# x loaded from SyncE's queue, the inverse in place, a smaller convolution, and work moved across stage borders in a convolution-attention-experts kernel

## The chip, the cores and the metric

One core of one Trainium2 chip. The metric is device time in microseconds (us), the median of several executions; the profile shows one execution. The engines: TensorE (PE; its weight loads PEld), VectorE (DVE), ScalarE (ACT), GpSimd (POOL) and SyncE (SP, which only issues transfers). All arithmetic is in f32.

## The reference, cut to what matters

Input x is 32 images of 16 x 16 positions with 128 channels. Three blocks follow one another, each with a residual:

```python
x = x + window_attention(group_norm(x))        # 8x8 windows, 16 heads of 8, bias and mask
t = x.reshape(32, 256, 128)
t = t + L1_attn(layer_norm(t))                 # below
t = t + L1_ffn(layer_norm(t))                  # 8 experts, 2 for each token

def L1_attn(x):                                # 8 heads of 16, M = 64 landmarks, l = 4
    h = layer_norm(x) * ln_w + ln_b
    q, k, v = split(h @ w_qkv)
    q_l, k_l = means of q, k over groups of 4 tokens
    attn1, attn2, attn3 = softmax(q k_l'), softmax(q_l k_l'), softmax(q_l k')
    attn2_inv = six rounds of z = z/4 (13 I - az (15 I - az (7 I - az)))
    out = attn1 @ attn2_inv @ (attn3 @ v)
    out = out + conv(v, w_res)                 # 33 taps along the tokens, one filter a head
    return x + out @ w_out + b_out

def L1_ffn(x):
    logits = x @ Wg + bg
    top 2 of 8 experts, softmax over the two
    for each chosen expert: (silu(x W1a + b1a) * (x W1g + b1g)) W2 + b2
    weighted sum of the two
```

## The kernel before

*window_attention* (lines 46 to 544). 16 steps of two images; a step has four units of two windows. TensorE's program (L277 to L302) works on several units at once: scores of unit n (L217), the transposes of the outputs of unit n-3 (L245) and of the probabilities of n-2 (L226), projections for the next step (q L189, k L193, v L202), the values of n-2 (L239) and the output projection of n-3 (L250). For step k+2 it transposes x at the end of the first unit (L170), takes the group means at the end of the second (L176) and the group variances near the start of the third (L183). VectorE adds the bias (L334), takes row maxima (L340), scales outputs (L347) and adds the residual (L353); POOL subtracts the maximum (L525) and makes the residual base x + bias (L511); ScalarE copies transposed outputs (L437) and probabilities (L431), takes exponentials and applies the norm.
x is loaded by ScalarE's queue (load_x, L122 to L126): at the first unit of step k, ahead of that unit's copies, ScalarE issues the load for step k+2, into the buffer of step k. So it waits until x of step k is transposed (xT_ready) and its residual base is made on POOL (xb_ready). SyncE issues the constants and then in each step 16 small copies that spread k over heads (spread_k, L128 to L135), once ScalarE has written k; the scores of the next step wait for them. Three engines and SyncE run the steps through schedule (L108), which puts 10 of the 16 into a hardware loop.

*norm_stats* (L549) turns row statistics into mean and reciprocal deviation, on VectorE with one square root on ScalarE; it is called for layer norm 1 and, as a stage of its own between two barriers, for layer norm 2.

*landmarks* (L619 to L968). A pipeline over the 32 images: projections, landmark means, attn2, attn3 and attn3 @ v. VectorE and POOL end it with the scaling constants of the inverse. SyncE loads the rows "hank" of the filters early.

*value_conv* (L973 to L1013). The convolution along 256 tokens as products with Toeplitz matrices: for each head, TensorE makes three 128 x 128 blocks (L987) from a reversal matrix and hank, ScalarE copies them to SBUF (L1003), and four products (two output halves by two input halves, 128 x 128 weights over 512 columns of images and channels, L995) give the result, which ScalarE (L1007) and VectorE (L1013) write back over v. A filter has 33 taps, so a block beside the diagonal is zero but for a corner.

*pinv_apply* (L1018 to L1159). Four groups of eight images (slots), six rounds each. At a group's start VectorE copies for each slot y = attn3 @ v into wy (L1133) and attn2 into am (L1134, a multiplication by 1); TensorE transposes am (L1091), ScalarE copies that (L1116), TensorE makes the Gram products (L1084), ScalarE scales them into wy (L1119), and the rounds begin with the squares (L1064). At the group's end TensorE applies am (L1076) and VectorE writes the eight results (L1150).

*attend* (L1164) is the last attention; it is not touched.

*experts* (L1358). Tokens are in four chunks of 8, 20, 24 and 12 tiles of 128. For a chunk ScalarE normalises rows (L1617), TensorE transposes them (L1532) and makes the logits (L1541), VectorE ranks the experts (compare to choose, L1687 to L1734), TensorE counts the chosen (counts, L1549 and L1550), VectorE turns counts into slots (place, L1747 to L1775) and POOL's queue scatters the rows into sorted order (L1850). Sorted tiles of 256 tokens then pass through their expert (transposes L1557, L1565, L1569, L1579), 92 in all, and POOL gathers the results (L1858). At the start TensorE's list is: transposes and logits of chunk 0, transposes and logits of all of chunk 1, then the counts of 0 and of 1. ScalarE takes the exponential of chunk 0's gap after all of chunk 1's rows.

Of the kernel before, what the change touches and what calls it, by code (L numbers as in the profile page):

```python
# [12 lines left out]
P = 128  # L13
# [32 lines left out]
def window_attention(nc, a, keep):  # L46
# [5 lines left out]
    with ExitStack() as ctx:  # L52
# [69 lines left out]
        def load_x(act, k, par):  # L122
            at_least(act, s["xT_ready"], k - 1)
            at_least(act, s["xb_ready"], k - 1)
            act.dma_start(x_in[par][:, :, :], a["x"][bass.ds(4 * k * P, 4 * P), :].rearrange("(a p) c -> p a c", p=P)
                         ).then_inc(s[f"x_loaded{par}"], 16)  # L126
# [126 lines left out]
        def _(pe):  # L253
# [23 lines left out]
            for n in range(N + 3):  # L277
# [187 lines left out]
        def _(act):  # L465
            load_x(act, 0, 0)
            load_x(act, 1, 1)
# [151 lines left out]
def landmarks(nc, a, keep):  # L619

    LKEYS = TOK + LM
    with ExitStack() as ctx:
# [33 lines left out]
        YC, CC = LKEYS, LKEYS + LM  # L656
        block = ctx.enter_context(nc.Block())

# [42 lines left out]
        def _(pe):  # L701
# [71 lines left out]
            for n in TICKS:  # L773
# [15 lines left out]
                if live(n + 3):  # L789
                    transpose_h(n + 3)  # L790

# [91 lines left out]
        def _(act):  # L883
# [31 lines left out]
            for n in TICKS:  # L915
# [8 lines left out]
                if live(n):  # L924
                    exp(n, 0)
                    exp(n, 1)

# [45 lines left out]
def value_conv(nc, keep):  # L973

    with ExitStack() as ctx:
        s = Sems(nc, ctx, "vc")
        hank, rev = keep["hank"], keep["rev"]
        toep = ctx.enter_context(nc.sbuf_tensor("vc_toep", [P, LH, 3, P], F32))
# [5 lines left out]
        def _(pe):  # L984
            for h in range(LH):
                at_least(pe, s["toep_done"], h - 3)
                pe.matmul(conv_ps[h % 4 // 2][h % 2][:, :, :].rearrange("p n d -> p (n d)")[:, 0:3 * P], rev[:, :], hank[:, h, :],  # L987
                          start=True, stop=True).then_inc(s["toep_ready"], 1)
            pe.wait_ge(s["toep_done"], LH)
            for h in range(LH):  # L990
# [969 lines left out]
```

## Time and profile before

| | us |
|---|---|
| median of 3 runs (1480.25 to 1483.78) | 1483.55 |
| the profiled execution | 1483.54 |
| its span, first to last instruction | 1481.8 |

The stages in the span, from the timeline: window attention to 403, layer norm 1 and landmarks to 616, convolution 617 to 655, inverse 656 to 940, last attention to 1076, layer norm 2 to 1081, experts to the end. In a row of the timeline stand the start, the duration, the engine, the line, the operation, output and inputs, the count of equal instructions merged, and in brackets how long the engine stood before it and for whom. A q behind an engine's name marks what its queue issues. A granted clock of 1.00 is 2.4 GHz on TensorE, 0.50 is 1.2 GHz.

### The profile page before, as it was taken

Reading aid. Unit: us, or ns where it says so; the run is one execution under the profiler, and the core shown is the slowest. Engines: PE = TensorE matmul, PEld = TensorE weight load, DVE = VectorE, ACT = ScalarE, POOL = GpSimd, SP = SyncE. Lnnn points to the kernel's source line nnn. Section 1 sums busy time; section 2 is a strip of 40 time slices with the busy share of each in tenths; the row PEclk is TensorE's granted clock in tenths of the full one; section 3 lists DMA queues with packets and bytes.
Section 4 is the critical chain, followed back from the end, with each engine's and each line's share of the span. In section 5 each row is a group of like instructions: output and inputs, shape, how many; then the busy total and the mean of one; then the engine's idle time right before and its main releaser. Section 6 shows DMA issues by size and latency. Waiting matters only on the chain. (4 is left out here: it accounts for less than half of the span.)

```text
span 1481.8 us, 45417 instructions
## 1 busy us (share of the span) xinstructions
PE 1257.4 (85%) x17502; PEld 1039.1 (70%) x17502; DVE 922.6 (62%) x2366; ACT 819.3 (55%) x1984; POOL 748.9 (51%) x856
## 2 busy tenths in 40 slices
PE   5889898899769999788999999699954889999960
PEld 3566666666558888548898989688853788988950
DVE  2666666677637676226877878699843646555552
ACT  1465655556448888424464545356644766666630
POOL 2343344434387776005564747222217767774575
PEclk9999999999879999799998989799956999999985
DMA  3100000000020000029000000111042334555552
GB/s 44 28 25 23 24 22 26 27 23 20 5 67 27 24 27 24 8 73 257 3 4 3 4 3 4 32 36 37 20 117 79 105 118 131 160 153 142 137 137 62
DMA packets 144593, 83.69 MB, mean 56 GB/s; under 512 B 39248, under 2 KB 139024, under 8 KB 144400
## 3 DMA queue, kind: packets, MB, share of 16 engines
q1 hardware_dynamic: 127760, 59.96, 14.9%
q0 software_dynamic: 8192, 16.79, 3.6%
q10 hardware_dynamic: 8448, 4.20, 1.0%
q8 instruction: 141, 2.31, 0.6%
q14 instruction: 52, 0.43, 0.1%
HBM read 35.82 MB, written 40.89 MB: 52 GB/s over the span
## 5 line engine op out<-in xcount | busy, mean ns | idle before, releaser
L1159 POOL TENSOR_TENSOR pi_base<-pi_wy,pi_lin 128x320 f32<-128x320 f32 x192 | 159.2, 868 | 158.4 <-ACT pi_lin L1124 158.4
L525 POOL TENSOR_TENSOR wa_sc<-wa_sc,wa_mx 128x1024 f32<-128x1024 f32 x64 | 121.7, 1902 | 203.8 <-DVE wa_mx L340 203.8
L1850 POOL DMA_INDIRECT x_sorted<-moe_vn,moe_idx x128 | 131.0, 1024 | 78.3 <-DVE moe_idx L1775 39.9
L1797 DVE SCALAR_TENSOR_TENSOR moe_act<-moe_g,moe_ws,moe_sil 128x256 f32<-128x256 f32 x184 | 80.5, 479 | 125.8 <-ACT moe_sil L1636 123.9
L1858 POOL DMA_INDIRECT moe_gb<-y_sorted,moe_idx x128 | 121.8, 951 | 67.0 <-issue 33.5
L1123 ACT ACTIVATE pi_w<-pi_ps 128x256 f32<-128x256 f32 x192 | 87.2, 454 | 87.9 <-PE pi_ps L1064 87.9
L1139 DVE SCALAR_TENSOR_TENSOR pi_cub<-pi_ps,pi_wy 128x320 f32<-128x320 f32 x192 | 94.4, 492 | 64.0 <-ACT pi_lin L1124 45.1
L1064 PE MATMUL pi_ps<-pi_wy 64*64 64x80 f32 x3072 | 112.5, 230 | 5.2 <-issue 5.2
L334 DVE TENSOR_TENSOR wa_sc<-wa_s,wa_bm 128x512 f32<-128x512 f32 x128 | 82.3, 685 | 53.8 <-PE wa_s L217 53.8
L1070 PE MATMUL pi_ps<-pi_cub,pi_w 64*64 64x80 f32 x3072 | 113.3, 231 | 2.6 <-issue 2.6
L1064 PEld LDWEIGHTS pi_ps<-pi_wy 64*64 64x64 f32 x3072 | 109.7, 134 | 5.7 <-issue 5.6
L1070 PEld LDWEIGHTS pi_ps<-pi_cub,pi_w 64*64 64x64 f32 x3072 | 110.5, 135 | 2.9 <-issue 2.9
L1579 PEld LDWEIGHTS moe_y<-moe_ws,moe_act 128*128 128x128 f32 x736 | 96.6, 193 | 22.0 <-DVE moe_act L1797 17.8
L1579 PE MATMUL moe_y<-moe_ws,moe_act 128*128 128x128 f32 x736 | 98.6, 277 | 14.7 <-DVE moe_yo L1804 14.7
L1124 ACT ACTIVATE pi_lin<-pi_ps 128x320 f32<-128x320 f32 x192 | 99.3, 517 | 0.0
L1565 PE MATMUL moe_a<-moe_xT,moe_ws 128*128 128x256 f32 x368 | 96.9, 386 | 1.4 <-ACT moe_ws L1646 1.4
L239 PEld LDWEIGHTS wa_o<-wa_vx,wa_pT 128*64 128x64 f32 x2048 | 67.7, 138 | 42.2 <-ACT wa_onT L437 30.1
L1569 PE MATMUL moe_g<-moe_xT,moe_ws 128*128 128x256 f32 x368 | 95.1, 381 | 0.0
L239 PE MATMUL wa_o<-wa_vx,wa_pT 128*64 128x18 f32 x2048 | 70.1, 211 | 26.7 <-ACT wa_pT L431 26.6
L1646 ACT ACTIVATE moe_ws<-moe_w_all 128x772 f32 x92 | 78.0, 847 | 23.4 <-issue 23.4
L1144 DVE SCALAR_TENSOR_TENSOR pi_wy<-pi_base,pi_ps 128x320 f32<-128x320 f32 x192 | 81.2, 482 | 5.5 <-PE pi_ps L1070 4.4
L437 ACT ACTIVATE wa_onT<-wa_o 128x128 f32<-128x128 f32 x64 | 17.8, 278 | 115.6 <-PE wa_o L245 83.7
(230 smaller groups left out, 3103.4 us busy)
## 6 DMA issues: line engine op xcount, KB each, us to landing
moe_xr<-x_sorted SPq DMA_DIRECT2D x92, 128.0 KB, 2.6
y_sorted<-moe_yo SPq DMA_DIRECT2D x92, 128.0 KB
wa_x_in<-in_x ACTq DMA_DIRECT2D x16, 256.0 KB, 2.7
wa_kx<-wa_kT SPq DMA_DIRECT2D x256, 16.0 KB
q_scratch<-lm_qs SPq DMA_DIRECT2D x32, 128.0 KB, 1.7
at_qT<-q_scratch SPq DMA_DIRECT2D x32, 128.0 KB, 2.1
out<-keep_t SPq DMA_DIRECT2D x32, 128.0 KB
x_sorted<-pi_zeros SPq DMA_DIRECT2D x2, 1984.0 KB
```

Source lines behind the costliest of these rows:

```text
L239: m = pe.matmul(o_ps[64 * w:64 * w + 64, c:c + 2 * (HD + 1)], pT[u % 2][:, j, 64 * w:64 * w + 64], vx[k % 2][:, 2 * u + w, j, :, :], start ...
L525: pool.tensor_tensor(sc[u][:, :, :], sc[u][:, :, :], mx[u][:, :].unsqueeze(2).to_broadcast([P, HEADS, E]), ALU.subtract).then_inc(s["sub_d ...
L1064: m = pe.matmul(prod(i, WID)[r, j, :], wy[i][r, j, 0:LM], wy[i][r, j, :], start=True, stop=True)
L1070: m = pe.matmul(prod(i, WID)[r, j, :], w2[i][r, j, :], cub[i][r, j, :], start=True, stop=True)
L1124: act.activation(flat(lin[i]), bank[i][:, 0:LP * WID], ACT.Copy, scale=15.0 / 13.0).then_inc(s[f"lin_done{i}"], 1)
L1139: dve.scalar_tensor_tensor(out=flat(cub[i]), in0=bank[i][:, 0:LP * WID], scalar=-1.0 / 7.0, in1=flat(wy[i]), op0=ALU.mult, op1=ALU.add).th ...
L1159: pool.tensor_tensor(base[i][:, :, :], wy[i][:, :, :], lin[i][:, :, :], ALU.subtract).then_inc(s[f"base_done{i}"], 1)
L1565: m = pe.matmul(a_ps[i % 2][:, f, :], ws[i % WS][:, P * f:P * f + P], xT[i % 2][:, :], start=True, stop=True)
L1569: m = pe.matmul(g_ps[i % 2][:, f, :], ws[i % WS][:, DFF + P * f:DFF + P * f + P], xT[i % 2][:, :], start=True, stop=True)
L1579: m = pe.matmul(y_ps[:, P * b:P * b + P], act_in[i % 2][:, f, P * b:P * b + P], ws[i % WS][:, 2 * DFF + P * f:2 * DFF + P * f + P], start= ...
L1850: pool.indirect_dma_start(out=x_sorted[c][:, :], out_offset=bass.IndirectOffsetOnAxis(ap=idx[:, k, FIRST[c] + T:FIRST[c] + T + 1], axis=0) ...
L1858: pool.indirect_dma_start(out=gb[n % GB][:, :], out_offset=None, in_=y_sorted[c][:, :], in_offset=bass.IndirectOffsetOnAxis(ap=idx[:, k, F ...
```

## The change

x is loaded by SyncE, whose steps are written out without the loop: in the prologue behind three constants, in a step ahead of the copies of k. The group variance stands behind the transposes of its unit. The Toeplitz blocks are made at the end of the landmark stage's lists, in its PSUM banks, and kept. In the convolution the two products on the diagonal are each split into two halves of the output rows (64 columns of weights), and the two beside it are cut to a corner of 32 rows by 64 columns. In the inverse, TensorE reads attn2 where it lies; the next group's y is copied slot by slot behind each result. The arithmetic of layer norm 2 stands at the start of VectorE's and ScalarE's lists in the expert stage. The counts of chunk 0 stand behind the first logits of chunk 1, and its exponential behind the third group of chunk 1's rows.

```diff
@@ window_attention
-        def load_x(act, k, par):
...
+        def load_x(sp, k, par):
+            at_least(sp, s["xT_ready"], k - 1)
+            at_least(sp, s["xb_ready"], k - 1)
+            sp.dma_start(x_in[par][:, :, :], ...)
...
             sp.dma_start(ident[:, :], a["ident"]).then_inc(s["c_loaded"], 16)
+            load_x(sp, 0, 0)
+            load_x(sp, 1, 1)
...
             def step(sp, k, par, a2, a1):
+                if a1:
+                    load_x(sp, k + 2, par)
                 if a2:
                     spread_k(sp, k + 1, par ^ 1)
-            schedule(sp, step)
+            for k in range(STEPS):
+                step(sp, k, k % 2, k + 1 < STEPS, k + 2 < STEPS)
...
-                if k + 2 < STEPS and u == 2:
-                    group_var(pe, k + 2, n - 3)
                 if n >= 3:
                     transpose_o(pe, n - 3)
                 if 0 <= n - 2 < N:
                     transpose_p(pe, n - 2)
+                if k + 2 < STEPS and u == 2:
+                    group_var(pe, k + 2, n - 3)
...
-                    if a1 and u == 0:
-                        load_x(act, k + 2, par)
@@ landmarks
+        def toep_bank(h):
+            return (vq_ps, kc_ps, sim_ps[:, 0, :], sim_ps[:, 1, :])[h % 4][:, 0:3 * P]
...
+            pe.wait_ge(s["t_loaded"], 16 * (1 + LH))
+            pe.wait_ge(s["v_done"], IMGS)
+            pe.wait_ge(s["q_done"], IMGS)
+            pe.wait_ge(s["col_done"], IMGS)
+            pe.wait_ge(s["pair_done"], LP * IMGS)
+            for h in range(LH):
+                at_least(pe, s["toep_done"], h - 3)
+                pe.matmul(toep_bank(h), rev[:, :], hank[:, h, :], start=True, stop=True).then_inc(s["toep_ready"], 1)
...
+            for h in range(LH):
+                act.wait_ge(s["toep_ready"], h + 1)
+                act.activation(toep[:, h, :, :]..., toep_bank(h), ACT.Copy).then_inc(s["toep_done"], 1)
@@ value_conv
-            pe.wait_ge(s["toep_done"], LH)
             for h in range(LH):
...
                 for c_out in range(2):
-                    for c_in in range(2):
-                        m = pe.matmul(conv_ps[h % 2][c_out][:, :, :], toep[:, h, 1 - c_in + c_out, :], v[:, :, c_in, h, :],
-                                      start=(c_in == 0), stop=(c_in == 1))
+                    for half in range(2):
+                        out = slice(64 * half, 64 * half + 64)
+                        pe.matmul(conv_ps[h % 2][c_out][out, :, :], toep[:, h, 1, out], v[:, :, c_out, h, :], start=True, stop=(half == c_out))
+                for c_out in range(2):
+                    rows, out = (slice(96, 128), slice(0, 64)) if c_out else (slice(0, 32), slice(64, 128))
+                    m = pe.matmul(conv_ps[h % 2][c_out][out, :, :], toep[rows, h, 2 * c_out, out], v[rows, :, 1 - c_out, h, :], start=False, stop=True)
                 m.then_inc(s["conv_ready"], 1)
@@ pinv_apply
-                    pe.wait_ge(s[f"am_ready{i}"], g + 1)
+                    at_least(pe, s[f"z_out{i}"], 2 * g)
                     for b in range(2):
-                        m = pe.transpose(bank[i][:, P * b:P * b + P], am[i][:, 2 * b:2 * b + 2, :]..., ident[:, :])
+                        m = pe.transpose(bank[i][:, P * b:P * b + P], own(g, i)[:, 2 * b:2 * b + 2, :]..., ident[:, :])
...
                         if r == 0:
                             pe.wait_ge(s[f"wy_ready{i ^ 1}"], 7 * g + 1)
+                            pe.wait_ge(s[f"y_in{i}"], 2 * (g + 1))
...
+            def take_y(n, i):
+                for hh in range(2):
+                    dve.tensor_copy(wy[i][HALF[hh], :, LM:WID], own_block(y_all, n, hh)[HALF[hh]]).then_inc(s[f"y_in{i}"], 1)
+
+            for i in range(SLOTS):
+                take_y(i, i)
             for g in range(IMGS // SLOTS):
-                for i in range(SLOTS):
-                    n = SLOTS * g + i
-                    for hh in range(2):
-                        dve.tensor_copy(wy[i][HALF[hh], :, LM:WID], own_block(y_all, n, hh)[HALF[hh]]).then_inc(s["y_in"], 1)
-                    dve.tensor_scalar(am[i]..., a_all[:, n * LP * LM:(n + 1) * LP * LM], 1.0, None, ALU.mult).then_inc(s[f"am_ready{i}"], 1)
...
+                    if g + 1 < IMGS // SLOTS:
+                        take_y(n + SLOTS, i)
@@ experts
             for g in range(groups(1)):
                 logits(1, g)
+                if g == 0:
+                    counts(0)
                 if g + 2 < groups(1):
                     transpose_rows(1, g + 2)
-            counts(0)
             counts(1)
...
+            act.wait_ge(s["arg"], 1)
+            act.activation(root[:, :], arg[:, :], ACT.Sqrt).then_inc(s["root"], 1)
...
                 if g >= 1:
                     copy_rows(1, g - 1)
+                if g == 2:
+                    exp(0)
             copy_rows(1, groups(1) - 1)
-            exp(0)
             exp(1)
...
+            dve.tensor_tensor(mean[:, :], halves[:, :, 0, 1], halves[:, :, 1, 1], ALU.add).then_inc(s["sums"], 1)
...
+            dve.tensor_tensor(rstd[:, :], guess[:, :], fix[:, :], ALU.mult).then_inc(s["rstd"], 1)
...
             dve.scalar_tensor_tensor(out=nmr[:, :], in0=mean[:, :], ...).then_inc(s["nmr_ready"], 1)
@@ conv_attn_moe
+                keep["toep"] = conv.enter_context(nc.sbuf_tensor("keep_toep", [P, LH, 3, P], F32))
...
-        norm_stats(nc, keep, "ln2", 1e-5, False)
         experts(nc, a, keep)
```

## Rows read from the trace of the kernel before

**Rows 1.** Stretches: us, busy and (x) of PE, PEld, DVE, ACT, POOL, clock, DMA.
```profile
57.95:356.72 298.77, 265.60 (x3277) 185.47 (x3276) 198.99 (x455) 173.02 (x339) 125.90 (x92) 0.95 0.09 24
290.80:312.78 21.98, 19.42 (x253) 13.70 (x252) 15.37 (x35) 13.27 (x27) 9.68 (x8) 1.00 0.09 25
211.18:218.44 7.26, 6.58 (x75) 5.25 (x71) 4.24 (x12) 3.14 (x6) 2.75 (x3) 0.76 0.09 21
303.10:308.76 5.66, 4.97 (x72) 3.80 (x72) 4.39 (x14) 3.06 (x7) 2.03 (x2) 1.00 0.09 22
356.72:375.87 19.15, 18.06 (x241) 12.21 (x241) 14.48 (x31) 13.31 (x26) 9.66 (x6) 1.00 0.06 16
```

**Rows 2.** Timeline of a first unit; the last row is section 6 of the page.
```profile
292.38 1.27 POOL L511 TENSOR_TENSOR wa_xb<-wa_x_in,wa_b_out 128x512 f32<-128x512 f32 x1
...
294.50 0.28 ACT L437 ACTIVATE wa_onT<-wa_o 128x128 f32<-128x128 f32 x1 [2.47 <-POOL wa_xb L511]
295.42 1.11 PE L239 MATMUL wa_o<-wa_vx,wa_pT 128*64 128x18 f32 x32 [1.53 <-ACT wa_pT L431]
297.64 0.60 PE L170 MATMUL wa_xT<-keep_ident,wa_x_in 128*128 128x128 f32 x4
298.18 1.09 PE L217 MATMUL wa_s<-wa_kx,wa_qT 64*64 64x512 f32 x8
wa_x_in<-in_x ACTq DMA_DIRECT2D x16, 256.0 KB, 2.7
```

**Rows 3.** Timeline of a third unit.
```profile
304.24 0.29 DVE L347 TENSOR_TENSOR wa_on<-wa_o,wa_rec 128x128 f32<-128x128 f32 x1
304.88 0.58 PE L183 MATMUL wa_y<-wa_gsq,wa_gavg 128*128 128x2 f32 x4 [0.69 <-DVE keep_t L353]
305.31 0.31 PE L245 MATMUL wa_o<-keep_ident,wa_on 128*128 128x128 f32 x1
```

**Rows 4.** Timeline: the Toeplitz products.
```profile
617.32 7.61 PE L987 MATMUL vc_ps<-keep_hank,keep_rev 128*128 128x384 f32 x16 [2.87 <-PEq L41]
```

**Rows 5.** Timeline: the end of one group of the inverse, the next one's start.
```profile
729.81 5.01 DVE L1150 TENSOR_SCALAR keep_y<-pi_ps,keep_crinv 64x64 f32<-64x64 f32 x16
734.85 0.41 DVE L1133 COPY pi_wy<-keep_y 64x64 f32<-64x64 f32 x2
740.75 3.69 PE L1084 MATMUL pi_ps<-pi_at 64*64 64x64 f32 x128
```

**Rows 6.** Timeline of the expert stage's start.
```profile
1081.48 0.23 DVE L1818 SCALAR_TENSOR_TENSOR moe_nmr<-keep_mean,keep_rstd 128x64 f32<-128x64 f32 x1 [0.77 <-PEq L41]
1094.40 0.17 DVE L1734 TENSOR_TENSOR moe_gap<-moe_top 128x8 f32<-128x8 f32 x1
1102.94 0.29 DVE L1747 TENSOR_TENSOR_SCAN moe_incl<-moe_seg,moe_rt 128x64 f32<-128x64 f32 x1 [8.38 <-PE moe_rt L1550]
1106.20 1.31 POOL L1850 DMA_INDIRECT x_sorted<-moe_vn,moe_idx  x1 [32.73 <-DVE moe_idx L1775]
1120.83 0.18 DVE L1775 CAST moe_idx<-moe_slot 128x40 uint32<-128x40 f32 x1
```

**Rows 7.** Timeline of the prologue.
```profile
4.50 0.43 SPq L148 DMA_DIRECT2D keep_nhalf<-in_nhalf  x1
8.03 0.23 DVE L370 COPY wa_b_vx<-wa_b_v 128x128 f32<-128x128 f32 x1 [3.85 <-DMA keep_nhalf<-in_nhalf]
```

**Rows 8.** Timeline, PE: first scores of the second unit in step 14.
```profile
362.06 1.09 PE L217 MATMUL wa_s<-wa_kx,wa_qT 64*64 64x512 f32 x8
```

**Rows 9.** Timeline: the copies of k in step 14, and the scores behind them.
```profile
362.88 11.60 SPq L135 DMA_DIRECT2D wa_kx<-wa_kT  x16
375.90 1.07 PE L217 MATMUL wa_s<-wa_kx,wa_qT 64*64 64x512 f32 x4 [0.77 <-issue]
```

**Rows 10.** Groups by line, 625.4 to 655; then a timeline's row of window attention.
```profile
L995 PE MATMUL vc_ps<-keep_v,vc_toep 128*128 128x512 f32 x64 | 28.5, 605 | 0.6 <-ACT vc_toep L1003 0.6
300.33 1.09 PE L202 MATMUL wa_pr<-wa_w_qkv,wa_xn 128*64 128x128 f32 x16
```

More of the change, by code:

```diff
@@ L656, in landmarks @@
         YC, CC = LKEYS, LKEYS + LM
+        toep, hank, rev = (keep[k] for k in ("toep", "hank", "rev"))
         block = ctx.enter_context(nc.Block())
+        def toep_bank(h):
+            return (vq_ps, kc_ps, sim_ps[:, 0, :], sim_ps[:, 1, :])[h % 4][:, 0:3 * P]
         TICKS = range(-3, IMGS + 2)
@@ L976, in value_conv @@
         s = Sems(nc, ctx, "vc")
[L977 to L978 removed]
+        toep = keep["toep"]
         v = keep["v"][:, :].rearrange("p (n c h d) -> p n c h d", n=IMGS, c=2, h=LH)[:, :, :, :, 0:LD]
@@ L1050, in prod, with own @@
             return bank[i][:, 0:LP * n].rearrange("p (j n) -> p j n", j=LP)
+        def own(g, i):
+            n = SLOTS * g + i
+            return a_all[:, n * LP * LM:(n + 1) * LP * LM].rearrange("p (j m) -> p j m", j=LP)
         def gram_of(i):
@@ L1071, in cubic, with apply @@
                 return m
-            def apply(i):
+            def apply(g, i):
                 for j in range(LP):
                     for r in HALF:
-                        m = pe.matmul(prod(i, LD)[r, j, :], am[i][r, j, :], wy[i][r, j, LM:WID], start=True, stop=True)
+                        m = pe.matmul(prod(i, LD)[r, j, :], own(g, i)[r, j, :], wy[i][r, j, LM:WID], start=True, stop=True)
                 return m
@@ L1088, in _ @@
                 for i in range(SLOTS):
-                    pe.wait_ge(s[f"am_ready{i}"], g + 1)
+                    at_least(pe, s[f"z_out{i}"], 2 * g)
                     for b in range(2):
-                        m = pe.transpose(bank[i][:, P * b:P * b + P], am[i][:, 2 * b:2 * b + 2, :].rearrange("p j m -> p (j m)"), ident[:, :])
+                        m = pe.transpose(bank[i][:, P * b:P * b + P], own(g, i)[:, 2 * b:2 * b + 2, :].rearrange("p j m -> p (j m)"), ident[:, :])
                     m.then_inc(s[f"at_ready{i}"], 1)
@@ L1388, in experts @@
         nmr = sb("nmr", [P, TILES])
+        st = keep["row_st"]
+        dd, var, arg, root, guess, fix = (sb(name, [P, TILES]) for name in ("dd", "var", "arg", "root", "guess", "fix"))
         vn = [sb(f"vn{i}", [P, CTS[i], P]) for i in range(CH)]
@@ L1816, in put_together @@
                                                  op0=ALU.mult, op1=ALU.add).then_inc(s["put_together"], 1)
+            halves = st[:, :].rearrange("p (n e c) -> p n e c", e=2, c=3)
+            dve.tensor_tensor(mean[:, :], halves[:, :, 0, 1], halves[:, :, 1, 1], ALU.add).then_inc(s["sums"], 1)
+            dve.tensor_tensor(dd[:, :], halves[:, :, 0, 1], halves[:, :, 1, 1], ALU.subtract).then_inc(s["sums"], 1)
+            dve.tensor_tensor(var[:, :], halves[:, :, 0, 2], halves[:, :, 1, 2], ALU.add).then_inc(s["sums"], 1)
+            dve.wait_ge(s["sums"], 3)
+            dve.tensor_scalar(mean[:, :], mean[:, :], 0.5, None, ALU.mult).then_inc(s["mean"], 1)
+            dve.tensor_tensor(dd[:, :], dd[:, :], dd[:, :], ALU.mult).then_inc(s["dsq"], 1)
+            dve.tensor_scalar(var[:, :], var[:, :], 1.0 / P, None, ALU.mult).then_inc(s["dsq"], 1)
+            dve.wait_ge(s["dsq"], 2)
+            dve.scalar_tensor_tensor(out=var[:, :], in0=dd[:, :], scalar=0.25, in1=var[:, :], op0=ALU.mult, op1=ALU.add).then_inc(s["var"], 1)
+            dve.wait_ge(s["var"], 1)
+            dve.tensor_scalar(arg[:, :], var[:, :], 1e-5, None, ALU.add).then_inc(s["arg"], 1)
+            dve.wait_ge(s["root"], 1)
+            dve.reciprocal(guess[:, :], root[:, :]).then_inc(s["guess"], 1)
+            dve.wait_ge(s["guess"], 1)
+            dve.tensor_tensor(fix[:, :], arg[:, :], guess[:, :], ALU.mult).then_inc(s["fix"], 1)
+            dve.wait_ge(s["fix"], 1)
+            dve.tensor_tensor(fix[:, :], fix[:, :], guess[:, :], ALU.mult).then_inc(s["fix"], 1)
+            dve.wait_ge(s["fix"], 2)
+            dve.tensor_scalar(fix[:, :], fix[:, :], -0.5, 1.5, ALU.mult, ALU.add).then_inc(s["fix"], 1)
+            dve.wait_ge(s["fix"], 3)
+            dve.tensor_tensor(rstd[:, :], guess[:, :], fix[:, :], ALU.mult).then_inc(s["rstd"], 1)
+            dve.wait_ge(s["rstd"], 1)
+            dve.wait_ge(s["mean"], 1)
             dve.scalar_tensor_tensor(out=nmr[:, :], in0=mean[:, :], scalar=-1.0, in1=rstd[:, :], op0=ALU.mult, op1=ALU.mult).then_inc(s["nmr_ready"], 1)
```

22 lines of the change are left out of this document (4 added, 18 removed).

## The prediction

> **What bounds the kernel now.** The kernel is a chain of stages with a barrier of all engines between them, so what a part is worth is read inside its stage. I read the page's slices first (PE busy in nine tenths of most slices, thin at the seams), then the table of stretches step by step, then the timeline inside one step and at each seam.
>
> *Window attention, some 400 us.* Thirteen steps, k = 1 to 13, that load x take 298.77 us, at a mean granted clock of 0.95; a step at 1.00 takes 21.98 [rows 1]. The difference, 298.77 - 13 x 21.98 = 13.0 us, is the price of stretches at the lower level (1.2 instead of 2.4 GHz): one unit with a mean of 0.76 takes 7.26, where the same unit at 1.00 takes 5.66 [rows 1]. The reader should see that TensorE is nearly full in a step (19.42 of 21.98) and that what is missing sits in two places. In the first unit ScalarE stands 2.47 us until POOL's residual base is done, because the load of x is in its queue and waits for that; PE, which needs ScalarE's copies of the probabilities, stands 1.53 behind it [rows 2]. In the third unit PE stands 0.69 in front of the group variance, with the transposes of the unit queued behind [rows 3].
>
> *The seams.* Between landmarks and convolution PE stands 2.87 us at a barrier and then builds the Toeplitz blocks for 7.61 with nothing beside them [rows 4]. In the inverse, each new group of eight waits for VectorE to write eight results (5.01) and then to copy eight inputs, 0.41 and a scaling each, until the Gram products start at 740.75 [rows 5]. In the expert stage VectorE has chosen the experts of the first chunk at 1094.57 and then stands 8.38 us until PE, which does the second chunk's logits first, has counted them; the scatter on POOL's queue, and so the first expert tile, hangs on that [rows 6].
>
> **The change, part by part**, against the profiled execution (span 1481.8, time 1483.54, hence 1.74 around the span; the median of the three runs is 1483.55, so the same).
>
> 1. *x on SyncE, prologue.* Two more issues stand ahead of six constants; one takes 0.43 and a gap [rows 7], so the last constant, for which the first VectorE copy waits 3.85, comes some 1.0 later: **+1.0**. Below: 0, if those copies had room; above: +2, if the 512 KB of x also delay the small transfers behind them in the same queue.
>
> 2. *x on SyncE, steps.* ScalarE's 2.47 goes. What is late next? The first unit now lasts 298.18 - 290.80 = 7.38 [rows 1, 2]. Step 14, which loads no x, does its own in 362.06 - 356.72 = 5.34; with the transposes of x (297.64 to 298.18 = 0.54) [rows 1, 2, 8] that is 5.88, if x is there. It hardly is: POOL's base ends 2.85 after the unit's start, and a load lands 2.7 after its issue [rows 2], so x comes at 5.55 and the unit ends at 6.1. SyncE's own order: the load stands ahead of the 16 copies of k, but those wait for ScalarE's k, which comes after 5.5, so nothing is queued behind a stalled load. From the first of the 16 to the scores that need them takes 375.87 - 362.88 = 13.0, and there PE waited 0.77 for the rest of it [rows 9]; in the new step the three later units last 14.4, so 1.1 of cover stays. **Saved per step 1.3**; bounds 0.5 (x a microsecond later) and 1.5 (5.88).
>
> 3. *Group variance after the transposes.* They still need VectorE's scaled output, ready at 304.53, against a start at 305.31 today [rows 3]; with the usual 0.1 of signalling that is 0.2 after the 0.46 of the variance has moved behind. VectorE reads the variance after its row maximum, so nobody waits for it. **Saved per step 0.2**; bounds 0 and 0.65.
>
> So a step takes 20.5, and 13 x 20.5 = 266.5. Which falls of the clock stay? They came behind PE's waits; the long wait is the one that goes. I keep the three that stand in the third unit, at 7.26 - 5.66 = 1.6 each: 271.3, against 298.77: **-27.4**. Bounds: -32 (no falls), -13 (the 1.0 per step alone, all falls kept).
>
> 4. *Toeplitz blocks in the landmark stage.* The same 8 products and copies run behind the last values on PE while VectorE and POOL finish the scaling constants. PE's 2.87 goes, a barrier (0.8, as at [rows 6]) comes behind them: **-2.0**; bounds -0.6 and -3.
>
> 5. *Smaller convolution.* Today 32 products of 128x128 weights over 512 columns, in 64 pieces, take 28.5: 0.89 a product, 3.56 a head [rows 10]. The new head has six: two pairs on column halves, one pair of 32-row corners. If the two of a pair run side by side a head takes 3 x 0.89 = 2.67. For it: 16 pieces of 128 columns on column halves take 1.09, not 16 x 0.11 = 1.78 [rows 10]; the scores, on four quarters, 8 pieces of 512 in 1.09, not 3.56 [rows 8]. 1.09 instead of 0.89 says that a change of shape costs up to 0.20; there are two in a head, and I take half: 2.87. Saved 8 x 0.69: **-5.5**; bounds -7.1 and, all six one after another, +16. The Trainium skill, "TensorE: Matmul & The Clock Gate", Step-by-step, says of the products' streaming that a product costs its columns, whatever the rows; by that alone this part is +14 instead of -5.5 (first rival). The same skill, "TensorEngine Tiling (Array Packing)", Key Properties, has tiles run in parallel and a change of tiling mode drain the engine, which is how the trace reads.
>
> 6. *Attention 2 in place.* At a group's end VectorE now does, per slot, two results (0.626) and the next input (0.41): 1.04. The bank of slot 7 is free at 729.81 + 7 x 1.04 + 0.63 = 737.7, its transposes and the Gram products follow at 738.3 instead of 740.75 [rows 5]. PE goes through grams and squares in order, so this is passed on whole: 2.45, three times. In the first group the copies and scalings stand ahead of the transposes likewise; I take the same 2.5. **-9.9**; bounds -6 (nothing in the first group) and -12.
>
> 7. *Layer norm 2 in the expert stage.* One barrier, 0.77, goes [rows 6]; the arithmetic is the same. **-0.8**. SyncE's loads of weights start some 4 us earlier, beside it; nobody waits for them today.
>
> 8. *Counts moved.* PE waits for the choice and counts before the second chunk's second group. The scan can start when the choice is done, 1094.6 instead of 1102.94: -8.3. It pushes the second chunk's logits by some 2 us, and the exponential loads its table in between; cover: that chunk's slots (1120.83) are used when POOL has sent the first chunk's 16, 20 us after 1106.20 [rows 6], and both ends move. Tiles, gathers and the end follow the first tile: **-8.1** after a little signalling; bounds -4 and -8.4.
>
> Sum: 1.0 - 27.4 - 2.0 - 5.5 - 9.9 - 0.8 - 8.1 = -52.7. Span 1429.1, time **1431**.
>
> **The rivals.**
> *Products one after another.* Six products a head cost 5.3 instead of 3.56: part 5 is +14 to +16 instead of -5.5, time 1452. Against it: [rows 8, 10]. Chance 0.08.
> *The wait passes from ScalarE to PE.* If x lands 1.3 later than I think, PE stands before its transposes, as long as today, and the falls stay: only 0.2 x 13 of part 2 and 3 is left, time 1431 + 25 = 1456. For it: x already comes 0.2 later than PE could use it (6.1 against 5.88). Against: SyncE's queue is empty at that moment. Chance 0.09.
> *The moved counts don't bring the scatter forward*, because PE, at the lower clock there, or ScalarE's table load holds the routing: part 8 falls to nothing, 1439. Chance 0.06.
> *Slower: the clock.* In the third unit (1 - 0.76) x 2 x 7.26 = 3.5 us at the lower level cost 1.6: 0.46 per us. Window attention is the place. Today 298.77 x 0.05 x 2 = 30 us of the 13 steps are low. If the new rhythm put the fall into every step and held it for 12 us, 156 us would cost 72, where my sum keeps 4.8: 1431 + 67 = 1498. It decides from about 9.5 us in each step, where it eats the whole 52.7. Against it: every fall here came behind a wait of PE, and the waits get shorter. Chance 0.02.
>
> **How the numbers follow.** My forecast has 0.75; inside it the time lies between 1418 (no falls, 2.67 a head, 5.88 a unit) and 1443 (half of part 2, -6 in part 6). With the third rival inside and the first at its edge, **1416 to 1452** holds about 0.8. About 0.3% is what a measurement of this kernel can tell from no change (4.5 us): only the slower rival, or several parts failing together, lies above 1479. Faster 0.96, same 0.01, slower 0.03.
>
> **What would show it.** Right: ScalarE's wait for POOL's base gone, the first unit near 6.1 with PE waiting, if at all, in front of x's transposes; mean clock of the steps above 0.95; the 2.9 us per head; Gram products some 8.5 us after the last round; the scan within 0.5 us of the gap. Wrong: a head of the convolution that takes 5.3; PE waiting for the copies of k at the steps' start; a step of 22 with SyncE's loads late.

## The result, and the profile after

The kernel after takes 1427.15 us (median of 4 runs, 1422.97 to 1429.33), the kernel before 1483.66 in the same comparison (4 runs, 1480.25 to 1485.89): ratio 0.962, 95% interval 0.959 to 0.965. The forecast was 1431, in a range of 1416 to 1452. The profiled execution of after is the shortest of the four, 1422.97 with a span of 1421.2, so its span is 60.6 below that of before where the medians differ by 56.5; where the 4 us lie is a question below.

Read in the order of before. First the stretches (us, busy and instructions of PE, PEld, DVE, ACT, POOL, granted clock, share and rate of the DMA engines): the 13 steps, one step, its third unit, step 14.

```profile
58.14:325.42 267.28, 253.67 (x3277) 177.28 (x3276) 198.79 (x455) 175.19 (x339) 125.94 (x92) 1.00 0.10 27
263.62:284.13 20.51, 19.50 (x253) 13.64 (x252) 15.36 (x35) 13.48 (x27) 9.69 (x8) 1.00 0.10 27
274.81:280.11 5.30, 4.90 (x72) 3.85 (x72) 4.40 (x14) 3.11 (x7) 1.67 (x2) 1.00 0.09 23
325.42:344.60 19.18, 18.07 (x242) 12.24 (x241) 14.48 (x31) 13.31 (x26) 9.69 (x6) 1.00 0.06 15
```

Against [rows 1]: a step has gone from 21.98 to 20.51, and the clock stands at 1.00 in all of the 267 us where it was 0.95. Then the timeline of a first and a third unit of that step (start, us, engine, line, operation, output<-inputs, shape; in brackets the idle time before it and who ended it).

```profile
265.20 1.27 POOL L512 TENSOR_TENSOR wa_xb<-wa_x_in,wa_b_out 128x512 f32<-128x512 f32 x1
...
266.55 0.37 SPq L125 DMA_DIRECT2D wa_x_in<-in_x  x1
...
269.30 0.66 PE L175 MATMUL wa_xT<-keep_ident,wa_x_in 128*128 128x128 f32 x4 [0.27 <-DMA wa_x_in<-in_x]
...
269.89 1.09 PE L222 MATMUL wa_s<-wa_kx,wa_qT 64*64 64x512 f32 x8
...
276.30 0.33 PE L250 MATMUL wa_o<-keep_ident,wa_on 128*128 128x128 f32 x1 [0.40 <-DVE wa_on L352]
...
277.34 0.51 PE L188 MATMUL wa_y<-wa_gsq,wa_gavg 128*128 128x2 f32 x4
```

SyncE issues x when POOL's base is done, 2.9 us into the unit; x is there 5.7 after the unit's start, and PE now stands for it (0.27 here, 0.10 to 0.47 over the 13 steps), no longer for ScalarE (1.53 at [rows 2]). The unit lasts 6.27. In the third unit the wait in front of the transposes is 0.40, where 0.69 stood in front of the variance [rows 3].

The seam in front of the convolution, and one head of it:

```profile
582.98 0.16 DVE L893 RECIPROCAL keep_crinv<-lm_cr 128x1 f32<-128x1 f32 x1
...
588.31 0.49 ACT L942 ACTIVATE keep_toep<-lm_sim 128x384 f32<-128x384 f32 x1 [0.15 <-PE lm_sim L803]
...
589.80 1.94 PE L1006 MATMUL vc_ps<-keep_v,keep_toep 128*64 128x512 f32 x8 [1.52 <-PEq L41]
...
592.67 2.00 PE L1006 MATMUL vc_ps<-keep_v,keep_toep 128*64 128x512 f32 x8
...
594.60 1.11 PE L1009 MATMUL vc_ps<-keep_v,keep_toep 32*64 32x512 f32 x4
...
595.64 2.00 PE L1006 MATMUL vc_ps<-keep_v,keep_toep 128*64 128x512 f32 x8
```

A head takes 595.64 - 592.67 = 2.97: four half products in 1.93, two corners in 1.04. The end of a group of the inverse and the next one's start:

```profile
685.86 0.60 DVE L1163 TENSOR_SCALAR keep_y<-pi_ps,keep_crinv 64x64 f32<-64x64 f32 x2
686.49 0.41 DVE L1144 COPY pi_wy<-keep_y 64x64 f32<-64x64 f32 x2
...
693.36 0.60 DVE L1163 TENSOR_SCALAR keep_y<-pi_ps,keep_crinv 64x64 f32<-64x64 f32 x2
...
694.01 0.69 PE L1103 MATMUL pi_ps<-keep_ident,keep_attn 128*128 128x128 f32 x2 [0.63 <-DVE keep_y L1163]
...
694.64 3.23 PE L1096 MATMUL pi_ps<-pi_at 64*64 64x64 f32 x128
```

The Gram products start 8.78 us after the first result is begun; it was 10.94 [rows 5]. Part of that time PE runs at the lower clock, in both kernels; the experiment on the next group shows what this costs. And the expert stage's start:

```profile
1029.81 0.23 DVE L1863 SCALAR_TENSOR_TENSOR moe_nmr<-keep_mean,keep_rstd 128x64 f32<-128x64 f32 x1
...
1042.72 0.17 DVE L1755 TENSOR_TENSOR moe_gap<-moe_top 128x8 f32<-128x8 f32 x1
...
1042.99 0.29 DVE L1768 TENSOR_TENSOR_SCAN moe_incl<-moe_seg,moe_rt 128x64 f32<-128x64 f32 x1
...
1046.26 1.31 POOL L1895 DMA_INDIRECT x_sorted<-moe_vn,moe_idx  x1 [23.73 <-DVE moe_idx L1796]
```

The scan follows the gap at once, where 8.38 stood in front of it [rows 6]. With the same marks in both timelines the span divides as follows (us; a stage goes from the mark of the row above to its own; behind the last mark 8.3 us follow in both kernels, to the end of the span, in which the last rows are written out):

| stage, up to | before | after | difference | forecast |
|---|---|---|---|---|
| scores of step 1 | 57.95 | 58.14 | +0.2 | +1.0 |
| steps 1 to 13 | 298.77 | 267.28 | -31.5 | -27.4 |
| PE's last product of window attention | 44.97 | 43.45 | -1.5 | 0 |
| PE's last values in the landmark stage | 212.76 | 212.39 | -0.4 | 0 |
| first product of the convolution | 11.06 | 8.54 | -2.5 | -2.0 |
| its last product | 28.51 | 23.61 | -4.9 | -5.5 |
| last result of the inverse | 285.82 | 274.99 | -10.8 | -9.9 |
| end of the last attention | 135.31 | 135.81 | +0.5 | 0 |
| last step of layer norm 2 (moe_nmr) | 6.33 | 5.60 | -0.7 | -0.8 |
| first scatter | 24.72 | 16.45 | -8.3 | -8.1 |
| VectorE's last addition | 367.24 | 366.65 | -0.6 | 0 |
| sum | | | -60.5 | -52.7 |

### The profile page after: what moved, and what is told of

The parts are those of the page before. It is cut to its first block and busy times, and to the rows that moved or that the text cites. A ratio compares the mean times of both kernels' runs of the same rounds, so it can differ in the third digit from the quotient of the medians.

```text
span 1421.2 us, 45385 instructions
## 1 busy us (share of the span) xinstructions
PE 1231.7 (87%) x17534; PEld 1021.6 (72%) x17534; DVE 915.2 (64%) x2334; ACT 820.5 (58%) x1984; POOL 746.7 (53%) x856
## 5 line engine op out<-in xcount | busy, mean ns | idle before, releaser
L1596 PEld LDWEIGHTS moe_y<-moe_ws,moe_act 128*128 128x128 f32 x736 | 95.6, 191 | 20.9 <-DVE moe_act L1818 16.6
L345 DVE TENSOR_REDUCE wa_mx<-wa_sc 128x16 f32<-128x1024 f32 x64 | 78.1, 1220 | 2.2
L1586 PEld LDWEIGHTS moe_g<-moe_xT,moe_ws 128*128 128x128 f32 x368 | 71.1, 193 | 10.0
```

Source lines behind the costliest of these rows:

```text
L1586: m = pe.matmul(g_ps[i % 2][:, f, :], ws[i % WS][:, DFF + P * f:DFF + P * f + P], xT[i % 2][:, :], start=True, stop=True)
L1596: m = pe.matmul(y_ps[:, P * b:P * b + P], act_in[i % 2][:, f, P * b:P * b + P], ws[i % WS][:, 2 * DFF + P * f:2 * DFF + P * f + P], start= ...
```

## The experiments

*Which part of the change took the clock's falls away?* Two kernels from the one before, each with one edit. First x on SyncE alone:

```diff
-                    if a1 and u == 0:
-                        load_x(act, k + 2, par)
...
+                if a1:
+                    load_x(sp, k + 2, par)
                 if a2:
                     spread_k(sp, k + 1, par ^ 1)
```

> The kernel before with x loaded by SyncE and nothing else of the change. Theory (the clock's falls in window attention follow PE's long wait in the first unit): the first unit goes from 7.38 to about 6.3 us, a step at full clock from 21.98 to 20.9, and at most three falls stay (those of the third unit, 4.8 us): the 13 steps take 272 to 277 us instead of 298.8, the time is 1457 to 1462. Rival (the falls follow PE's 0.69 us in front of the group variance, which this kernel keeps): seven or more falls stay, the 13 steps take 283 to 286, the time is 1469 to 1472.

Measured: 1460.03 (1459.16 to 1461.24), ratio 0.983 (0.982 to 0.985). Stretches of the 13 steps and of the third unit of step 3, and from the timeline the product inside that unit:

```profile
57.93:333.64 275.71, 259.49 (x3277) 181.00 (x3277) 198.76 (x455) 175.87 (x339) 125.95 (x92) 0.98 0.10 27
110.90:118.17 7.27, 6.59 (x73) 5.25 (x72) 4.39 (x14) 3.34 (x7) 3.48 (x4) 0.77 0.10 24
```
```profile
112.67 0.59 PE L188 MATMUL wa_y<-wa_gsq,wa_gavg 128*128 128x2 f32 x4 [0.68 <-DVE keep_t L358]
```

The first unit takes 6.1 to 6.3, a step at full clock 20.7 to 20.9, and three stretches at the lower level are left, in the third units of steps 3, 8 and 13, each right behind the 0.68 in front of the variance. The second kernel moves the variance alone:

```diff
-                if k + 2 < STEPS and u == 2:
-                    group_var(pe, k + 2, n - 3)
                 if n >= 3:
                     transpose_o(pe, n - 3)
                 if 0 <= n - 2 < N:
                     transpose_p(pe, n - 2)
+                if k + 2 < STEPS and u == 2:
+                    group_var(pe, k + 2, n - 3)
```

> The kernel before with the group variance issued behind the transposes and nothing else of the change. Theory (the falls follow the long wait in the first unit, which stays): a step at full clock goes from 21.98 to 21.6 to 21.8, five or more falls stay, the 13 steps take 290 to 296 us, the time is 1475 to 1481. Rival (the falls follow the wait in front of the variance, which goes): no fall stays, the 13 steps take 281 to 284, the time is 1466 to 1469.

Measured: 1478.23 (1472.17 to 1480.69), ratio 0.994 (0.992 to 0.996). The 13 steps, a step at full clock, and one with a fall:

```profile
62.52:352.67 290.15, 261.57 (x3277) 182.25 (x3276) 199.05 (x455) 172.31 (x339) 125.07 (x92) 0.96 0.09 25
241.29:262.90 21.61, 19.34 (x253) 13.74 (x252) 15.36 (x35) 13.25 (x27) 9.68 (x8) 1.00 0.10 26
262.90:286.21 23.31, 20.98 (x253) 14.46 (x252) 15.42 (x35) 13.24 (x27) 9.68 (x8) 0.93 0.09 24
```

Six falls are left, all begun late in a first unit, none in a third; the kernel before has eight, five begun in first units and three in third units. So each group of falls goes with the wait that it stands behind: the long one in the first unit carries five or six, the short one in the third three. Alone the two edits save 298.77 - 275.71 = 23.1 and 298.77 - 290.15 = 8.6, together 31.5, so they add up.

*What a late x costs.* The kernel after, with x's load behind the first of SyncE's copies of k, a wait that the change avoids:

```diff
                 sp.dma_start(kx[par][r, :, h % 8, :], kT[r, :, :]).then_inc(s[f"kx_loaded{par}"], 16)
+                if h == 0 and 0 < k and k + 1 < STEPS:
+                    load_x(sp, k + 1, par ^ 1)
...
-                if a1:
-                    load_x(sp, k + 2, par)
```

> The kernel after with the load of x issued on SyncE behind the first of the 16 copies of k instead of ahead of them. Theory (the load must not stand behind anything that waits for ScalarE's k, which comes 6.2 us after the unit's start): x lands some 4 us later, PE stands 3.5 to 4.5 us before x's transposes in each of 13 steps, and behind so long a wait the clock falls again in most steps, 1.5 to 2.5 us each time: a step takes 24 to 27 us, the time is 1475 to 1510. Rival (a wait of PE alone does not bring the falls): a step takes 24 to 24.7 at full clock, the time is 1470 to 1480.

Measured: 1511.87 (one run), against 1482.16 for the kernel before on that chip. One step, and the product that waits in it:

```profile
278.69:305.46 26.77, 21.82 (x254) 14.86 (x253) 15.11 (x35) 13.59 (x27) 9.71 (x8) 0.87 0.08 20
```
```profile
288.55 1.12 PE L175 MATMUL wa_xT<-keep_ident,wa_x_in 128*128 128x128 f32 x4 [4.45 <-DMA wa_x_in<-in_x]
```

Steps take 26.0 to 27.3. PE's wait adds 4.45 - 0.27 = 4.2, the other 2.1 of 26.77 - 20.51 = 6.3 is a fall of the clock, in every step: PE is busy for 21.82 instead of 19.50, at 0.87 instead of 1.00. The time is 1.9 us above what was expected. The same load, one queue place later, turns the gain into a loss.

*Is it x that ends the first unit at 6.27?* The kernel after with a third buffer, so that the load need not wait for POOL's base (TensorE, POOL and SyncE then count buffers by k % 3, and POOL's steps, like SyncE's, are written out without the loop):

```diff
-        x_in = [sb(f"x_in{i}", [P, 4, P]) for i in range(2)]
+        x_in = [sb(f"x_in{i}", [P, 4, P]) for i in range(3)]
...
-            at_least(sp, s["xT_ready"], k - 1)
-            at_least(sp, s["xb_ready"], k - 1)
+            at_least(sp, s["xT_ready"], k - 2)
+            at_least(sp, s["xb_ready"], k - 2)
```

> The kernel after with a third buffer for x, so that its load no longer waits for POOL's base of the step before. Theory (the first unit of a step lasts 6.1 to 6.4 us because x lands only some 5.6 us after the unit's start): x is there early, the first unit goes to 5.9, a step from 20.55 to 20.1 to 20.2, 13 steps save 4 to 6 us against the kernel after, the time is 1421 to 1423. Rival (another engine's copies hold the unit as well): the load is early, the unit stays at 6.1 to 6.4, the time at 1427.

Measured: 1419.94 (1417.59 to 1423.80), ratio to before 0.958 (0.955 to 0.962). The 13 steps, and the transposes of x in one of them, which wait for nothing:

```profile
61.59:322.26 260.67, 250.92 (x3278) 178.41 (x3277) 198.78 (x455) 175.06 (x339) 125.95 (x92) 1.00 0.10 27
```
```profile
247.25 0.60 PE L175 MATMUL wa_xT<-keep_ident,wa_x_in 128*128 128x128 f32 x4
```

The unit goes to 5.77, the 13 steps save another 6.6, a little more than expected. POOL's base still ends 2.85 us after the unit's start, so it is x's coming early that does it, not POOL's other program.

*Do half products run side by side?* First the order in which they are listed:

```diff
-                for c_out in range(2):
-                    for half in range(2):
+                for half in range(2):
+                    for c_out in range(2):
```

> The kernel after, with the four half products of a head in another order: first both outputs' lower column halves, then both upper ones, so that neighbours use the same columns. Theory (two neighbours on different column halves run side by side): the four then run one after another, 3.6 to 4.0 us instead of 1.94 to 2.0, a head takes 4.6 to 5.0 instead of 2.96, the eight heads 13 to 16 us longer, the time is 1440 to 1443. Rival (a product with weights of 64 columns is simply shorter, whatever stands beside it): a head stays at 2.96, the time at 1427.

Measured: 1428.20; a head still takes 2.97. The theory's reasoning fell, but not for the rival's reason, as the weight loads say: they still come in twos. The rows do not name the column half of a piece, but the next experiment shows that pieces on one half follow one another; so the two of a pair lie on different halves, and the second product of one half, listed ahead of the other half's first, does not hold that up.

```profile
597.96 2.01 PE L1006 MATMUL vc_ps<-keep_v,keep_toep 128*64 128x512 f32 x8
...
598.47 0.15 PEld L1006 LDWEIGHTS vc_ps<-keep_v,keep_toep 128*64 128x64 f32 x2 [0.30 <-issue]
```

To take the partner away, all four products were put on the lower half, both corners on the upper one:

```diff
                     for half in range(2):
-                        out = slice(64 * half, 64 * half + 64)
+                        out = slice(0, 64)
```

> The kernel after, with all four half products of a head written to the lower column half and both corners to the upper one; so the upper halves' products of the convolution are left out. Theory (products run side by side only on different column halves): with nothing beside them six products take their full time, 6 x 0.89, a head 5.3 to 5.7 us instead of 2.96, the stage 19 to 22 longer, the time 1445 to 1450. Rival (a product with weights of 64 columns is simply half as long): a head stays at 2.96, the time at 1427.

```profile
604.03 3.77 PE L1006 MATMUL vc_ps<-keep_v,keep_toep 128*64 128x512 f32 x8
...
604.53 0.13 PEld L1006 LDWEIGHTS vc_ps<-keep_v,keep_toep 128*64 128x64 f32 x1 [0.31 <-issue]
...
607.74 1.10 PE L1009 MATMUL vc_ps<-keep_v,keep_toep 32*64 32x512 f32 x4
```

Measured: 1443.21 (one run). The four now take 607.74 - 604.03 = 3.71, one by one, a head 4.74, the convolution 37.64 instead of 23.61. So a half product costs as much as a whole one, and the gain is the partner's. The expectation of 5.3 to 5.7 missed: the two corners, now on the same columns but on different rows, still took 1.04 together.

*What a change of shape costs.* The corners of every second head ahead of its halves, so that the shape changes once a head:

```diff
+                first = h % 2 == 0
...
+                if first:
+                    main()
+                    m = corners()
+                else:
+                    corners()
+                    m = main()
...
```

> The kernel after, with every second head's corners ahead of its halves, so that the change between 128-row and 32-row products comes once a head instead of twice. Theory (a head of 2.96 us is 6 x 0.445 for three pairs and two changes of 0.145): two heads take 5.63 instead of 5.92, the eight heads 23.4 instead of 23.6 plus some of the 0.29 per pair, 0.9 to 1.2 us less between the first and the last product; the time moves by no more than that. Rival (the 0.145 is the wait for the copies of the head before): the heads stay at 2.96.

Measured: two heads 5.56 to 5.64 us, first to last product 22.59 instead of 23.61: 8 changes of shape instead of 15, hence 1.02 / 7 = 0.15 each. The time of the one run, 1431.29, tells nothing of 1 us.

*What holds the next group of the inverse?* All eight results first, then the eight inputs:

```diff
-                    if g + 1 < IMGS // SLOTS:
-                        take_y(n + SLOTS, i)
+                if g + 1 < IMGS // SLOTS:
+                    for i in range(SLOTS):
+                        take_y(SLOTS * (g + 1) + i, i)
```

> The kernel after, with VectorE at a group's end writing all eight results of the inverse first and only then the eight next inputs (after the change they take turns). Theory (PE's transposes wait for slot 7's result, so the seven inputs ahead of it are on the path): the result of slot 7 comes 7 x 0.44 = 3.1 us earlier, the Gram products start 6.2 us after the last round instead of 9.24, the squares, which need the inputs, follow at once; 3.0 us at three boundaries, 9 in all, the time is 1418. Rival (the inputs, now later, hold the squares): the Gram products come 3 us earlier, the squares not, the time is 1425 to 1427.

Measured: 1416.27 (1414.90 to 1416.49), ratio to before 0.953 (0.952 to 0.955).

```profile
691.18 5.01 DVE L1163 TENSOR_SCALAR keep_y<-pi_ps,keep_crinv 64x64 f32<-64x64 f32 x16
...
696.62 2.10 PE L1096 MATMUL pi_ps<-pi_at 64*64 64x64 f32 x128
```

The Gram products start 5.44 after the first result is begun, not 8.78, and take 2.10 instead of 3.23. The second gain is the clock's: PE is busy in all of these stretches, from the Gram products' start on, here at 1.00, in after at 0.60, and in the kernel before, where they take 3.69, at 0.50. Before, after, this kernel:

```profile
740.75:744.44 3.69, 3.69 (x133) 3.69 (x134) 0.00 (x0) 2.85 (x7) 0.00 (x0) 0.50 0.02 4
```
```profile
694.64:697.87 3.23, 3.23 (x135) 3.23 (x136) 0.00 (x0) 2.40 (x7) 0.00 (x0) 0.60 0.02 5
```
```profile
696.62:698.72 2.10, 2.10 (x135) 2.10 (x136) 1.79 (x11) 1.85 (x6) 0.00 (x0) 1.00 0.03 8
```

From the first result to the squares the three boundaries take 14.41 each in the kernel before (mean clock 0.65 to 0.66), 11.84, 11.50 and 12.24 in after (0.64 to 0.86), and 7.35 each here, at 1.00. Against after that is 13.5, of which 10.0 is the earlier start and 3.5 the clock; 1.1 is lost elsewhere, and the inverse takes 260.7 instead of 273.2. That the clock stays up here goes with shorter waits of PE (0.16 in front of its last transposes, not 0.63), but no run shows that they are the cause.

*Has the moved exponential a share in the 8.3 us?* Only its place is put back:

```diff
-                if g == 2:
-                    exp(0)
             copy_rows(1, groups(1) - 1)
+            exp(0)
             exp(1)
```

> The kernel after with the first chunk's exponential back behind the second chunk's rows on ScalarE; the counts stay early. Theory (the scatter hangs on the counts alone): the scan starts 0.3 us after the gap as in the kernel after, the scatter 16.5 us after the layer norm's last result as there; only VectorE's weights of the first chunk, and behind them the second chunk's choice, come later, by up to 3 us; the time stays at 1425 to 1430. Rival (the moved exponential had a share in the 8.3 us): the scatter comes later by more than 1 us.

Measured: 1427.86 (one run). Scan 0.27 behind the gap's start, first scatter 16.45 behind layer norm 2, both as in after. VectorE does stand 4.89 for the exponential, but the second chunk's choice comes when PE's logits do, 22.08 after layer norm 2 in both kernels. The exponential's move brings nothing here.

*Where do the 4 us between profile and median lie?* The kernel after once more:

> The kernel after, unchanged, timed again. Theory (the profile shown of it lacks a stretch at the lower clock in step 0, which later profiles of its kin have and which costs 3.5 to 5 us): this time or in most runs step 0 lasts 25 to 27 us instead of 21.9, the median lies at 1426 to 1429. Rival (step 0 falls only where the kernel differs): the median lies at 1422 to 1424.

Measured: 1428.70 (1426.61 to 1434.22), ratio 0.965 (0.963 to 0.968). The theory's median came, its reason did not: step 0 lasts 21.97 here. The profiled execution, 1429.53, is 6.5 us longer in span than the first one, and 4.9 of that lie in the inverse, where the clock is low for 35.7 us instead of 27.4. Its stretch there, after's first, then this one:

```profile
615.24:888.40 273.16, 257.74 (x7232) 251.12 (x7232) 203.27 (x513) 143.47 (x448) 159.19 (x192) 0.95 0.17 48
```
```profile
615.37:893.44 278.07, 259.81 (x7232) 252.77 (x7232) 203.70 (x513) 143.75 (x448) 159.30 (x192) 0.94 0.17 47
```

*The edits together.* Third buffer, results first, corners in turns; and a second kernel in which ScalarE also writes half of each result:

```diff
...
+                    act.wait_ge(s[f"z_ready{i}"], g + 1)
+                    act.activation(own_block(y_all, SLOTS * g + i, 1)[HALF[1]], prod(i, LD)[HALF[1]], ACT.Copy,
+                                   scale=crinv[HALF[1], 0:1]).then_inc(s[f"z_out{i}"], 1)
...
```

> The kernel after with three edits together: the third buffer for x, the eight results of the inverse ahead of the eight inputs, and the corners taking turns in front and behind. Theory (each saves what it saved alone, 6.6 and 12.4 and 1.0 us in the profiles): 20 us less than the kernel after on the same chip, 1406 to 1409. Rival (they share their gain through the clock, which falls elsewhere when a wait goes): 1411 to 1416.

> The same three edits, and ScalarE writing the second half of each result of the inverse while VectorE writes the first. Theory (at a group's end VectorE's 8 x 0.62 is longer than PE's last products, 3.9 us): each of the four ends gets 1.0 us shorter, 3 to 5 us less than without this, 1401 to 1406. Rival (PE's products, and behind them its own transposes, set the end as well): within 1 us of the kernel without it.

Measured: 1410.27 (1405.32 to 1414.18) and 1410.28 (1406.90 to 1410.93), ratios to before 0.953 (0.950 to 0.955) and 0.952 (0.950 to 0.954), so both beat both kernels: 18.4 under after on the same chip. That is between the sum of 20 and its rival, and 5 runs do not decide. ScalarE's help moves no time. At the first boundary, at full clock, the results end 3.58 after the first is begun instead of 5.01, right behind PE's last products, but the Gram products start only 0.38 earlier (5.06), since PE, busy without a gap, has its own transposes to do. At the other two the clock falls, which it does not in the kernel without the help, and the squares come 10.10 and 8.58 after the first result instead of 7.35.

## Why the prediction held, and where it did not

*The clock (term of parts 2 and 3).* This is the step that failed: "I keep the three that stand in the third unit". The change itself cuts the wait that those three stand behind, from 0.69 to 0.40, and x on SyncE alone keeps exactly three, in third units. All 13.0 us of falls went, not 8.2; that is 4.8 more than the term had, of which steps of 20.56 instead of 20.5 take back 0.8. The rule that was used, a fall stands behind a wait, held in these steps (in the inverse it does not, as the last section shows); it was not applied to the short wait that part 3 of the same sum cuts.

*x on SyncE.* The first unit came to 6.27 for 6.1, ended by x as forecast; the third buffer shows it. The rival that hands the wait on to PE did not happen, but its price is real: with x 4.2 later, steps of 26.77 and a kernel slower than before.

*Group variance.* 0.36 a unit (5.66 to 5.30) for 0.2, inside its bounds.

*Prologue.* +0.2 for +1.0. The two issues push the last constant's issue back by 1.09 (4.50 [rows 7] to 5.59), but VectorE's copy only from 8.03 to 8.28: the constant landed 2.7 after its issue instead of 3.5. That x now runs in the same queue as the constants, not beside them, may be why; no run shows it.

```profile
5.59 0.43 SPq L150 DMA_DIRECT2D keep_nhalf<-in_nhalf  x1
...
8.28 0.23 DVE L375 COPY wa_b_vx<-wa_b_v 128x128 f32<-128x128 f32 x1 [4.09 <-DMA keep_nhalf<-in_nhalf]
```

*Toeplitz.* -2.5 for -2.0, PE's 2.87 gone and, about as forecast, a barrier of 1.0 behind the last copy (its end at 588.80, the first product at 589.80).

*Convolution.* -4.9 for -5.5: the pairs are as costed (3 x 0.89 = 2.67), a change of shape costs 0.15 and not 0.10, two a head (2.97 - 2.67 = 0.30, and 0.15 again from the kernel with fewer changes). Against the prediction's first rival, products one after another: the Trainium skill, "TensorE: Matmul & The Clock Gate", Step-by-step, has a product cost its columns whatever the rows, and the half products on one half agree that this is so of each product by itself: four take 3.71, which is 4 x 0.89 and a change of shape. What saves is that two run at once, which the same skill, "TensorEngine Tiling (Array Packing)", Key Properties, allows for different tiles, and 1.93 for four agrees. Key Properties of the same page of the Trainium skill has a change of tiling mode drain the engine; the 0.15 a change agrees with that, though no row names a drain.

*Attention 2 in place.* -10.8 for -9.9. The boundary is 2.16 shorter (10.94 to 8.78, forecast 2.45), the first group gave more: from its first transpose to the squares 8.58 became 5.44. Two things were not seen ahead: the inputs between the results still stand in the path, 3.3 us a boundary, and the boundaries lie partly at the lower clock, which the sum looked for in window attention alone. From the first result to the squares, clock included, they gave 2.57, 2.91 and 2.17.

*Layer norm 2 and counts.* -0.7 for -0.8 and -8.3 for -8.1, as costed. The second chunk's choice came earlier (22.1 after layer norm 2 instead of 25.1), where the prediction feared 2 us later. The Toeplitz blocks, layer norm 2 and the counts had no kernel of their own; what is said of them is read from the two timelines.

*The sum.* 60.5 in the profile for 52.7; 4.1 of the missing 7.8 lie in the 13 steps (4.8 of clock, less the longer steps) and 1.5 is a fall in the last steps, behind the 0.77 of [rows 9], that was not in the sum. The forecast of 1431 lies 4 from the median and 8 from the profiled execution, because other executions give some of it back to the clock elsewhere, in the repeated one 4.9 in the inverse. That the median came as near as 4 is in this part luck: the falls that the sum kept in the steps are gone, and others, which it did not look at, stand in for them. Why the clock falls in the inverse in one execution and not in another stays open.

## What to carry over

Put a load in the queue whose order of waits matches it, and then look who is late next; here one queue place decided between -31 us and a slower kernel. Where a fall of the clock stands behind a wait, ask of every part of a change whether it shortens or makes such a wait, before costing the falls that stay. An output that frees a buffer should not stand in line behind an input that nobody needs yet. And where the same products take longer in one kernel than in another, read the granted clock beside them before a wait is blamed: at the group boundaries of the inverse it was the clock.

## What the runs showed of the hardware

In the 13 steps of the kernel before, PE stood 1.19 to 1.81 us in each first unit, and five of them had a fall to the lower level behind that; it stood 0.68 to 0.80 in each third unit, and three fell. With 0.39 to 0.51 there and 0.10 to 0.47 in the first unit none did. With 4.28 to 4.68, in the kernel with the late x, it fell in every step.

A fall needs no wait of PE. In the inverse of the kernel with ScalarE's help PE was busy in all of the eight us ahead of one, at full clock, and behind it too; the clock fell in the middle of 128 products of 16 columns. Why it did so here, and not behind the same products in the kernel without that help, was not found.

```profile
742.83 4.46 PE L1102 MATMUL pi_ps<-pi_wy,keep_attn 64*64 64x16 f32 x128
```
```profile
738.00:746.00 8.00, 8.00 (x255) 8.00 (x252) 6.66 (x18) 3.46 (x12) 4.20 (x6) 1.00 0.02 4
746.00:750.82 4.82, 4.82 (x41) 4.45 (x37) 3.42 (x18) 3.40 (x10) 0.00 (x0) 0.50 0.00 0
```

Step 0 is a place of its own: leaving aside the kernel with the late x, nine of the profiles here had a stretch at the lower level in it, and took 24.1 to 27.1 us for it, and four, both of after among them, took 21.9 to 22.0. The kernel with the late exponential, which differs from after only a thousand microseconds later, is one of the nine; so it is not the work ahead that decides, and what does was not found. The stretches of step 0 in that kernel and in after:

```profile
36.27:61.76 25.49, 21.48 (x164) 12.15 (x164) 12.21 (x23) 10.04 (x19) 8.95 (x9) 0.87 0.08 22
```
```profile
36.26:58.14 21.88, 17.87 (x164) 9.84 (x164) 12.39 (x23) 9.81 (x19) 8.95 (x9) 1.00 0.10 25
```

In the convolution a product that waits for its column half did not hold up those listed behind it on the other half: the first two pieces of a head start 13 ns apart with both products of a half listed first, 7 ns apart with the halves in turns, where pieces that share one half follow at 0.44 us. The Trainium skill, "TensorE: Matmul & The Clock Gate", Step-by-step, has matrix products stay in program order. With both products of a half listed first, the weights still came in twos and a head at 2.97: the two differ, and the measurement decides.
